# Squares and per-head sums of a message chunk: one wide square per bank and a VectorE reduction, or 32 ScalarE squares that also leave their sums

**Trace summary.** The page is one execution under the profiler, slowest core; times in us unless marked ns, Lnnn a source line. Parts: engine busy times, 40 slices in busy tenths (PEclk is TensorE's granted clock), DMA queues, the critical chain, the costliest instruction groups (busy, mean ns, idle before and its releaser), DMA issues. The chain is left out here.

```text
span 4300.0 us, 43087 instructions
## 1 busy us (share of the span) xinstructions
PE 2640.2 (61%) x9931; PEld 1637.5 (38%) x9931; DVE 3467.4 (81%) x7243; ACT 1787.1 (42%) x3067; POOL 2557.7 (59%) x2373
## 2 busy tenths in 40 slices
PE   8936646566466665344444555538777777777871
PEld 1213323333233333111113454425555555555551
DVE  8977766677589999566666777769999999999996
ACT  0036644344234434112124555525555555555552
POOL 7777727777577776577775777702443434444334
PEclk9967768888789999555555555558889888889895
DMA  2257857777689999455542322212222222222221
GB/s 54 53 166 269 275 184 243 247 251 260 204 293 332 331 330 320 129 150 150 151 149 80 79 75 79 72 27 69 73 66 77 77 75 77 77 71 68 76 72 46
DMA packets 375499, 631.97 MB, mean 147 GB/s; under 512 B 168100, under 2 KB 173826, under 8 KB 369098
## 3 DMA queue, kind: packets, MB, share of 16 engines
q1 hardware_dynamic: 222598, 272.65, 19.9%
q10 hardware_dynamic: 77364, 282.79, 18.0%
q0 software_dynamic: 75408, 75.12, 9.0%
HBM read 271.44 MB, written 361.62 MB: 147 GB/s over the span
## 5 line engine op out<-in xcount | busy, mean ns | idle before, releaser
L520 POOL DMA_INDIRECT out<-outs,idx_out x392 | 552.3, 1409 | 919.5 <-DVE outs L1105 814.3
L847 PE MATMUL banks<-relw,xm 128*128 128x256 f32 x3136 | 881.8, 437 | 173.4 <-DVE xm L974 173.4
L1256 POOL DMA_INDIRECT rows<-table,row_of_src x784 | 809.9, 1033 | 282.3 <-issue 232.9
L847 PEld LDWEIGHTS banks<-relw,xm 128*128 128x128 f32 x3136 | 659.2, 218 | 359.7 <-issue 236.2
L1256 POOL DMA_INDIRECT rows<-nodes,srci x392 | 392.4, 1001 | 196.8 <-issue 194.7
L1256 POOL DMA_INDIRECT rows<-x_in,idx_dst x392 | 416.4, 1062 | 126.5 <-issue 118.9
L1505 DVE SCALAR_TENSOR_TENSOR score<-score,cont,rows 128x64 f32<-128x64 f32 x1170 | 333.4, 285 | 193.1 <-DMA rows<-table,row_of_src 156.1
L510 POOL DMA_INDIRECT rows<-table,row_of_src x392 | 377.6, 963 | 141.0 <-issue 112.4
L1862 PE MATMUL banks<-ident,zbuf 128*128 128x128 f32 x588 | 140.0, 382 | 496.8 <-DVE zbuf L1527 496.8
L1739 ACT COPY dots<-banks 128x512 f32<-128x512 f32 x147 | 86.2, 586 | 664.8 <-PE banks L1862 664.8
L1862 PEld LDWEIGHTS banks<-ident,zbuf 128*128 128x128 f32 x588 | 92.1, 192 | 564.1 <-DVE zbuf L1527 564.1
(11 more groups left out here) (332 smaller groups left out, 6022.1 us busy)
## 6 DMA issues: line engine op xcount, KB each, us to landing
table<-outs ACTq DMA_DIRECT2D x144, 512.0 KB, 3.1
hidden<-hT ACTq DMA_DIRECT2D x98, 512.0 KB, 4.6
xd<-hidden ACTq DMA_DIRECT2D x98, 512.0 KB, 5.0
layer_sums<-score SPq DMA_DIRECT2D x147, 256.0 KB, 4.6
table<-outs SPq DMA_DIRECT2D x147, 256.0 KB
selfr<-table SPq DMA_DIRECT2D x147, 256.0 KB, 2.9
msums<-xd SPq DMA_DIRECT2D x25, 1056.0 KB, 4.9
nodes<-prod ACTq DMA_DIRECT2D x48, 528.0 KB, 3.1
```

What stands on the lines that cost most here:

```text
L520: pool.indirect_dma_start(out=out[:, :], out_offset=bass.IndirectOffsetOnAxis(ap=idx_out[:, k * C + c:k * C + c + 1], axis=0), in_=o1[:, s ...
L847: ins = nc.tensor.matmul(bank[4 + c // 2][:, 256 * (c % 2):256 * (c % 2) + 256], xm[:, c, q * P:(q + 1) * P], relw[:, q, :], start=(q == 0 ...
L1256: pool.indirect_dma_start(out=ring[:, v, c, :], out_offset=None, in_=table_[:, :], in_offset=bass.IndirectOffsetOnAxis(ap=array[:, j:j + 1 ...
```

**Old kernel.**

| | before |
|---|---|
| median of 3 runs | 4305.62 us (4301.83 to 4308.82) |
| profiled execution | time 4302.14 us, span 4300.0 us |
| VectorE busy | 3467.4 us, 81% of the span |
| TensorE busy | 2640.2 us, 61% |
| ScalarE busy | 1787.1 us, 42% |
| GpSimd busy | 2557.7 us, 59% |
| 3300 to 3500 us (message stage): TensorE, VectorE, ScalarE busy | 155.85, 188.89 and 108.71 of 200 us |

**Task.**

```python
def exp_map_zero(v, c=C):
    norm = jnp.maximum(jnp.linalg.norm(v, axis=-1, keepdims=True), MIN_NORM)
    t = np.sqrt(c) * norm
    return jnp.tanh(t) * v / t
...
for r in range(R):
    xr = jnp.where((etype == r)[:, None], h_src_t, 0.0)
    msg_t = msg_t + jnp.einsum('ei,hio->eho', xr, rel_weight[r])
msg_h = exp_map_zero(msg_t)
...
nsq = jnp.sum(msg_h * msg_h, axis=-1)
lam = 2.0 / (1.0 - C * nsq + EPS)
w = alpha * lam
num = jax.ops.segment_sum(w[..., None] * msg_h, dst, num_segments=N)
```

**Modification.** In each of the four steps that take out a bank, the one square of 128x512 becomes eight squares of 128x64, one for each of two columns and four heads. Each also writes the sum of its 64 squares to its own column of a new strip `nsq` (128x32). VectorE's reduction of `sqb` (128x2048 to 128x32) is dropped, and the lower bound SQ_FLOOR is applied to `nsq`. The squares themselves are still written to `sqb`, and the plain copies are as before.

```diff
+        nsq = part(23 * CH + 8 * C, CH)
...
                 bk = bank[4 + m][:].rearrange("p (c f) -> p c f", f=H * D)
-                nc.scalar.activation(sqb[:, 2 * m:2 * m + 2, :], bk, ACT.Square)
+                for c in range(2):
+                    for h in range(H):
+                        n = (2 * m + c) * H + h
+                        nc.scalar.activation(sqb[:, 2 * m + c, h * D:h * D + D], bk[:, c, h * D:h * D + D], ACT.Square,
+                                             accum_out=nsq[:, n:n + 1])
                 nc.scalar.copy(rawsb[:, 2 * m:2 * m + 2, :], bk).then_inc(sm["rawsb"], 1)
...
                 if A:
                     dve.wait_ge(sm["rawsb"], t * 4 + 4)
-                    m = done(V.tensor_reduce(ka[0], sqb.rearrange("p c (h o) -> p (c h) o", o=D), AX.X, ALU.add))
                 if Cc:
                     dve.wait_ge(sm["updsq"], t - 1)
                     c1 = done(V.tensor_reduce(kc[2], updsq, AX.X, ALU.add))
                 if A:
-                    done.wait(m)
-                    ins = V.tensor_scalar(sqA, ka[0], SQ_FLOOR, None, ALU.max)
+                    ins = V.tensor_scalar(sqA, nsq, SQ_FLOOR, None, ALU.max)
```

**Effect.** Run time went down by 0.88%.

The changed kernel takes 4266.98 us (median, 4265.11 to 4273.62) beside 4306.49 us for the kernel before on the same chip: the ratio is 0.9912, with a 95% interval of 0.9895 to 0.993. It is faster by 0.9%, some 38 us, where 4340 us was predicted.

The account below looks back on a forecast made before the run. VectorE looked like the message stage's limit, but would mostly wait for the norms once its reduction went. A 15 us gain against 49 us of loss from ScalarE's added work made 34 us slower: 4340 us, range 4275 to 4465 us.

Parts of the forecast that it names:

- the price of a sum: ScalarE, message stage: a head's square at least 0.15 us plus 0.1 to 0.25 us for its sum; 0.32 us a head, 8.2 us added.
- The floor of 0.15 us: ScalarE: least cost of a 128x64 square, from a 128x512 square at 0.49 us and a 128x32 instruction at 0.13 us.
- the overshoot of 0.6 us: ScalarE, each chunk: 8.2 us of added work against 7.6 us of idle time between scaling and logarithm.
- The 0.4 us beside it: Message stage: late mask copies, which hold TensorE back, may add about 0.4 us a chunk to the overshoot.
- the 49 us of loss in the sum: Message stage: 1.0 us a chunk, overshoot plus late mask copies, in 49 chunks.
- The bookkeeping of idle time: ScalarE: 4.99 us idle before the squares of the running sums and 2.6 us before the one-hots, 7.6 us together.
- its strongest counter-case: Sums at 0.25 us a head or less: 6 us added fit idle time, about 4285 us; faster by over 0.2% had 0.31.
- Little of the 112 us will arrive: VectorE, 49 chunks: of 112 us of dropped reduction little arrives, as VectorE will mostly wait for the norms; 15 us allowed.
- 0.3 us a chunk: Message stage: gain allowed for VectorE's dropped reduction, 15 us in all.
- The small wait of the logarithm for VectorE's sums: ScalarE's logarithm waited for VectorE's sums about 0.16 us a chunk, against 2.6 us before it for TensorE's one-hot transposes.

**Why the prediction was wrong.**

**The main cause of the outcome.** The forecast was a kernel 34 us slower, and the measured one is 38 us faster, below the whole forecast range. It became faster because VectorE lost a reduction of 2.29 us a chunk while ScalarE's added work, 4.35 us a chunk, fitted into idle time. A chunk of the message stage went from 27.66 to 26.82 us, 40 us over 48 intervals. The added work alone, with the reduction kept, changed nothing (ratio 0.9997, 0.9987 to 1.0006). The reduction alone, taken away with nothing in its place, gave 22 us (0.9945, 0.9928 to 0.9961); why the two together gave 38 is not settled. Only that much of the 112 us of reduction arrived because, with the reduction gone, VectorE waits for ScalarE instead: its waits rose from 0.6 to 2.0 us a chunk.

**Step that failed: the price of a sum.** The prediction put a head's square with its sum at 0.32 us, so that 32 of them would add 8.2 us and overshoot 7.6 us of idle time. A pair costs 0.1975 us from start to start: 0.105 us for the square of 64 columns (with the sums left out) and 0.0925 us for the read. The floor of 0.15 us for the square alone, drawn from instructions of 32 columns on SBUF at 0.13 us, was already too high for a square that reads PSUM, and the read was put at 0.1 to 0.25 us and fell just under the lower end. At the measured price the added work is 4.35 us and not 8.2 us, and the overshoot of 0.6 us vanishes. The 0.4 us beside it, for late mask copies that hold TensorE back, had no source of its own and did not show either: TensorE's waits for mask copies rose from 1.7 to 4.0 us a chunk (38.1 to 88.6 us over 22), and the added work alone still changed nothing. Together these are the 49 us of loss in the sum. The Trainium skill, Perfetto Trace Analysis, Optimizing Scalar/DVE Operations, gives ScalarE about 51 ns of access overhead an instruction on PSUM and about 93 ns on SBUF. The Trainium skill, ScalarE: Activation LUTs, What ACT_TABLE_LOAD costs, gives 0.833 ns an element. An estimate from the two pages is 0.104 us for 64 columns out of PSUM, and the measured 0.105 us agrees.

**The bookkeeping of idle time was right.** The forecast named 7.6 us a chunk of ScalarE idle time between the scaling and the logarithm as the room for the work. 5.3 us of it was used: 4.99 became 1.55 us, and 2.6 became 0.74 us. The branch that the prediction named as its strongest counter-case, sums at 0.25 us or less that fit the idle time, is what happened, and its 4285 us was still 18 us too slow.

**"Little of the 112 us will arrive" was right, and its size was off.** The prediction argued that the logarithm waited for TensorE's one-hot transposes more than for VectorE, so VectorE would wait for the norms. With the reduction dropped, wide squares kept and no sums made at all (the per-head norms left out), the kernel gained only 22 us (ratio 0.9945, 0.9928 to 0.9961), and VectorE waited 1.7 us a chunk for the norms. That is the forecast mechanism, shown. The forecast allowed 0.3 us a chunk for it; 0.65 us was measured there (27.66 to 27.01 us, in its fastest execution; the 22 us are 0.46 us a chunk) and 0.84 us in the changed kernel. The small wait of the logarithm for VectorE's sums, 0.16 us, bounds only how much earlier the logarithm can start. It leaves out the chunks in which VectorE itself came to the norms after they were ready, where time also was to be had: before the change it waited for the norms in 9 of some 43 chunks only. That this is where the extra gain came from is argued, and no run tests it.

**It was not ScalarE's load that took the rest.** Without any of the added work, and without the reduction, the kernel was no faster than the changed one (0.9945 beside 0.9912). Adding 2 us a chunk of extra squares to that kernel left it as it was too, in two different places (0.9943 and 0.9935). The added work exchanged one wait of VectorE for another. Beside the kernel with neither sums nor reduction, the changed kernel's wait for the norms is 0.65 us a chunk in place of 1.7, but the wait ahead of the reduction that needs the update squares is 1.15 us in place of 0.4, as these squares now stand behind the added work. Taking only the reading of the sums away, 3 us a chunk, left the time as it was (0.992, 0.9902 to 0.9937), but there TensorE's idle gap came back before the first two columns and ScalarE's wait for the transposes rose from 0.74 to 1.8 us, so this run alone proves nothing.

The order of ScalarE's row is shown to count. That row holds the squares of the running sums, mask copies, the update squares and the copy of the one-hots; then come TensorE's transposes, the copy back and the logarithm. Moving two small instructions of it ahead of the running sums, the same work in another order, brought the changed kernel from a ratio of 0.9912 (0.9895 to 0.993) to 0.9872 (0.9855 to 0.9889), about 17 us.

**What stays open.** TensorE's clock has a part in that row. In one chunk of the kernel before, the first two columns of products, ahead of the one-hot transposes, took 6.16 us at a granted clock of 0.59; in one of the changed kernel, 3.71 us at 1.00. Over 40 chunks of each, the means are 5.8 and 4.2 us. The two chunks in TensorE's timeline, kernel before and then after (start us, duration us):

```profile
3503.94 6.16 PE L847 MATMUL banks<-relw,xm 128*128 128x256 f32 x16 [4.48 <-DVE xm L974]
```

```profile
3501.36 3.71 PE L848 MATMUL banks<-relw,xm 128*128 128x256 f32 x16 [0.67 <-DVE xm L979]
```

The granted clock around them, kernel before and then after; the columns are start:end and length in us, busy us and count of TensorE, weight loads, VectorE, ScalarE and GpSimd, granted clock, DMA share and GB/s:

```profile
3503.90:3510.00 6.10, 6.06 (x16) 4.69 (x16) 5.34 (x5) 3.85 (x7) 1.38 (x2) 0.59 0.99 268
```

```profile
3501.40:3506.30 4.90, 3.68 (x16) 2.91 (x16) 3.56 (x5) 4.90 (x22) 1.30 (x2) 1.00 0.94 274
```

ScalarE's added work does shorten these columns: with the reduction kept as well, they took 4.4 us on average and ScalarE's wait for the transposes fell from 2.6 to 0.9 us a chunk, at an unchanged time of the kernel. That the changed kernel gained time by this is not shown: with TensorE's idle gap moved away from the columns by extra wide squares, in the kernel without sums and reduction, they still took 5.45 us, and the kernel was no faster. Whether the changed kernel's lead over the one without sums and reduction (0.9912 beside 0.9945, intervals that just overlap) comes from the clock is not settled. Nor is it settled how much of the 74 us that did not arrive is the clock and how much the order; only the 17 us of the order was tested.

**What to carry to other kernels.**

Price a small ScalarE instruction by the distance between starts in the timeline, not by its duration: here pairs that last 303 and 288 ns cost 0.1975 us together, and 32 of them fitted where 0.6 us each would not have. Before an engine's saved time is counted, find the second chain that ends at the same point: here a saving of 2.29 us a chunk on an engine busy for 94% of the time was worth 0.84 us, because the norms and the update squares came from another row. When such a change falls short, look at the order of the small instructions in that row; here two of them moved into idle time gave back 17 us with no work taken away.

**What the runs showed of the hardware.**

- A sum by `accum_out` is an instruction of its own in the trace, ACTIVATION_READ_ACCUMULATOR, and adds 0.0925 us to a square's 0.105 us when they follow each other back to back. The Trainium skill, ScalarE activation tables: per-element evaluation and per-set limits, What a function is on this engine, says that the accumulator output adds the fp32 results along the free dimension into the engine's accumulator; the trace fits this: the sum is read out by an instruction of its own behind the square.
- The recorded duration of instructions in such a row grows: from 0.23 us for the first square of a bank (3502.95) to 0.27 us for its last, and up to 0.44 us two banks later in a chunk (3525.09), with a mean of 303 ns over 3400 to 4000 us and starts always about 0.1 us apart. A longer recorded duration is no sign of a slower engine there.
- TensorE's granted clock was 1.00 all through a 4.0 us idle gap of the changed kernel (3519.5 to 3523.5) and 0.65 in the 3.0 us of full work behind it. In the kernel with wide squares, no sums and no reduction, and with extra squares ahead of TensorE's last mask copies, it was 0.80 in a 3.6 us gap and 0.50 in the 3.7 us behind. A fall between the two levels (2.4 and 1.2 GHz) can come late in a gap or only once the work is running again:

```profile
3519.50:3523.50 4.00, 0.00 (x0) 0.00 (x0) 3.90 (x5) 4.00 (x29) 3.33 (x2) 1.00 0.04 13
3523.80:3526.80 3.00, 3.00 (x10) 1.96 (x9) 2.79 (x7) 2.30 (x18) 2.39 (x3) 0.65 0.09 26
```
